# Softmax attention: score products on their head's 32 rows, mask added in the maximum

### Which function is being tuned?

```python
# first layer
scores = jnp.einsum('bhqd,bhkd->bhqk', q, k) * scale + _sliding_mask(S)   # 0 or -1e30
attn = jax.nn.softmax(scores, axis=-1)
y = jnp.einsum('bhqk,bhkd->bhqd', attn, v)
...
# third layer
masked = (qb >= kb) & (idx[None, :] - idx[:, None] - 2 * (kb - qb) >= 1)
scores = jnp.einsum('bqhd,bkhd->bhqk', q, k) * attn_scale[0]
scores = jnp.where(mask[None, None], -jnp.inf, scores)
attn = jax.nn.softmax(scores, axis=-1)
```

### Which lines change?

The maximum pass no longer adds the mask on TensorE: VectorE adds it in the same instruction that takes the maximum, from a float32 table `max_mask` in SBUF. The score products of both passes read only their head's 32 partitions of the key and query tiles, on the array's matching 32 rows (`tile_position`). The zero-filled `k_head` tiles, their GpSimd fills and the placement DMAs are gone; there are four key tiles instead of two. The two passes' pieces now alternate, one of a head in the maximum pass and one of another head in the second pass (`ROW_OF_MAX` permutes the heads of the former so). VectorE issues one `settle`, a semaphore increment, ahead of each maximum inside the loop.

```diff
+    ROW_OF_MAX = [2, 3, 1, 0] if windowed else [3, 1, 0, 2]
+    MASKED = 2 if windowed else 4
...
-        k_st = [sb(f"k_st{i}", [P, CH], F32R) for i in range(2)]
-        k_head = [sb(f"k_head{g}", [P, GH, CH], F32R) for g in range(GROUPS)]
+        k_st = [sb(f"k_st{g}", [P, CH], F32R) for g in range(GROUPS)]
+        max_mask = sb("max_mask", [P, MASKED, P])
...
-                    for r in range(GH):
-                        rows = slice(QUAD * r, QUAD * r + QUAD)
-                        sp.dma_start(k_head[g][rows, r, :].bitcast(F32), k_st[g % 2][rows, :].bitcast(F32)).then_inc(k_placed[g], 16)
...
-                for g in range(GROUPS):
-                    pool.memset(k_head[g][:].bitcast(F32), 0.0).then_inc(zeroed, 1)
...
+                def head_rows(tile, r, a, nb):
+
+                    return tile[QUAD * r:QUAD * r + QUAD, a * P:(a + nb) * P]
...
+                def max_piece(g, s, k):
+
+                    r, slot = max_head(s), max_slots[s % SLOTS]
+                    if k >= len(slot):
+                        return
+                    a, b0, nb, col, u0, nu, mk = slot[k]
+                    mm = pe.matmul(SM[s % 2][:, col:col + nb * P], head_rows(q_st[g % 2], r, a, 1),
+                                   head_rows(k_st[g], r, b0, nb), start=k == 0, stop=k == len(slot) - 1,
+                                   tile_position=(QUAD * r, 0))
+                    if k == len(slot) - 1:
                         mm.then_inc(smax_full, 1)
...
+                    mm = pe.matmul(SE[s % NSE][:, col:col + nb * P], head_rows(k_st[g], r, a, 1),
+                                   head_rows(qm_st[g % 2], r, b0, nb), start=not windowed and k == 0,
+                                   stop=windowed and k == len(slot) - 1, tile_position=(QUAD * r, 0))
...
-                def max_masks(s):
-                    if windowed:
-                        pe.matmul(SM[s % 2][:], net.ident16[:], mask_rows(*MAX_MASK[s % SLOTS]), start=True, stop=False)
-                        return
...
+                    beside = None
+                    if s == 0:
                         for m in ahead_slots:
                             max_slot(c1, g1, m)
-                        exp_wait(c, g, s)
+                    elif len(ahead_slots):
+                        beside = ahead_slots[0]
+                    exp_wait(c, g, s)
+                    if windowed:
                         exp_masks(s)
...
+                    if beside is not None:
+                        max_wait(c1, g1, beside)
+                    for k in range(2):
+                        if beside is not None:
+                            max_piece(g1, beside, k)
+                        exp_piece(g, s, k)
+                    if not windowed:
+                        exp_masks(s)
+                    if beside is not None:
+                        for m in ahead_slots[1:]:
+                            max_slot(c1, g1, m)
...
+                    if not isinstance(i, int):
+                        settle(dve, net)
                     for a, b0, nb, col, u0, nu, mk in slot:
                         used = col + (u0 - b0) * P
-                        last = dve.tensor_reduce(mx[:, GH * g + r, a:a + 1], SM[s % 2][:, used:used + nu * P],
-                                                 AX.X, ALU.max)
+                        first = MASKED - nu if windowed else 0
+                        last = dve.tensor_tensor_reduce(SM[s % 2][:, used:used + nu * P], SM[s % 2][:, used:used + nu * P],
+                                                        max_mask[:, first:first + nu, :].rearrange("p n k -> p (n k)"),
+                                                        1.0, NEG * 2, ALU.add, ALU.max,
+                                                        mx[:, GH * g + r, a:a + 1])
```

More of the change, by code:

```diff
@@ L596, in softmax_attention @@
     if windowed:
-        MASKS, MAX_MASK, EXP_MASK = 6, [(0, 1), (1, 0)], [(4, 0), (3, 1)]
+        MASKS, EXP_MASK = 6, [(4, 0), (3, 1)]
         max_slots = [[(0, 0, 2, 0, 0, 1, [(0, 0)]), (1, 0, 2, 256, 0, 2, [(1, 256), (0, 384)])],
@@ L613, in softmax_attention, with max_head @@
     NSE = 3
+    ROW_OF_MAX = [2, 3, 1, 0] if windowed else [3, 1, 0, 2]
+    MASKED = 2 if windowed else 4
+    def max_head(s):
+        return ROW_OF_MAX[s // SLOTS]
     NV = N // GH
@@ L685, in softmax_attention @@
         A, B = BANK["A"], BANK["B"]
-        masks_loaded, zeroed = sem("masks_loaded"), sem("zeroed")
+        masks_loaded, zeroed, mask_made = sem("masks_loaded"), sem("zeroed"), sem("mask_made")
         full = {b: sem(f"full_{b}") for b in "AB"}
@@ L691, in softmax_attention @@
         split_ready = sem("split_ready")
-        k_placed = [sem(f"k_placed{g}") for g in range(GROUPS)]
         smax_full, smax_read = sem("smax_full"), sem("smax_read")
@@ L712, in _ @@
             def _(sp):
[L713 to L718, removed]
-                    for r in range(GH):
-                        rows = slice(QUAD * r, QUAD * r + QUAD)
-                        sp.dma_start(k_head[g][rows, r, :].bitcast(F32), k_st[g % 2][rows, :].bitcast(F32)).then_inc(k_placed[g], 16)
                 def before():
-                    place(0, 0)
-                    place(0, 1)
+                    pass
                 def body(c, lag, more):
-                    for g in range(GROUPS):
[L729 to L732, removed]
+                    if lag is not None:
+                        norm.sp_save(sp, lag)
                 def after():
@@ L794, in max_wait @@
                         pe.wait_ge(split_ready, 2 * i + 2)
-                        pe.wait_ge(k_placed[g], 16 * GH * (c + 1))
                     if not start(i) or s >= 2:
@@ L818, in max_scores, with exp_piece @@
                         mm.then_inc(smax_full, 1)
-                def exp_scores(g, s):
+                def exp_piece(g, s, k):
                     r, slot = s % GH, exp_slots[s // GH]
[L822 to L826, removed]
-                        mm.then_inc(sexp_full, 1)
@@ L840, in exp_masks @@
+                    a, b0, nb, col, u0, nu, mk = slot[k]
+                    mm = pe.matmul(SE[s % NSE][:, col:col + nb * P], head_rows(k_st[g], r, a, 1),
+                                   head_rows(qm_st[g % 2], r, b0, nb), start=not windowed and k == 0,
+                                   stop=windowed and k == len(slot) - 1, tile_position=(QUAD * r, 0))
+                    if windowed and k == len(slot) - 1:
+                        mm.then_inc(sexp_full, 1)
                 def exp_masks(s):
@@ L852, in max_slot @@
                     max_wait(c, g, s)
[L853 to L858, removed]
+                    for k in range(2):
+                        max_piece(g, s, k)
                 def slots(c, g, s, c1, g1, ahead_slots):
-                    if windowed:
+                    beside = None
+                    if s == 0:
                         for m in ahead_slots:
                             max_slot(c1, g1, m)
-                        exp_wait(c, g, s)
+                    elif len(ahead_slots):
+                        beside = ahead_slots[0]
+                    exp_wait(c, g, s)
+                    if windowed:
                         exp_masks(s)
[L867 to L873, removed]
+                    if beside is not None:
+                        max_wait(c1, g1, beside)
+                    for k in range(2):
+                        if beside is not None:
[6 more added lines that the diff above has]
+                            max_slot(c1, g1, m)
                 def pv_batch(c, g, b):
@@ L1128, in values_last, with split @@
                     dve.tensor_copy(vals[:, :, GH * (GROUPS - 1):, 0:DH], v_last[:]).then_inc(v_ready, 1)
-                def split(e, c, placed=None):
+                def split(e, c, after=None):
                     g, k = int(e[1]), int(e[0] == "K")
                     dve.wait_ge(free["A"], nth("A", e, c) + 1)
-                    if placed is not None:
-                        dve.wait_ge(k_placed[placed[1]], 16 * GH * (placed[0] + 1))
-                    dst = (k_st if k else q_st)[g % 2]
+                    if after is not None:
+                        wait(dve, exp_done, after * N)
+                    dst = k_st[g] if k else q_st[g % 2]
                     dve.scalar_tensor_tensor(out=dst[:], in0=raw_hi[k][:].bitcast(F32), scalar=net.const[:, k:k + 1],
@@ L1141, in maximum @@
                 def maximum(c, g, s):
-                    r, slot = s // SLOTS, max_slots[s % SLOTS]
+                    r, slot = max_head(s), max_slots[s % SLOTS]
                     i = c * GROUPS + g
@@ L1231, in body @@
                             if s == AT_K + 1 and (g < 2 or more):
-                                split(f"K{g2}", c, (c, g))
+                                split(f"K{g2}", c, i - 1)
                             if s == AT_START + 1 and g == 1 and lag is not None:
@@ L1274, in _ @@
```

(8 more changed lines are left out.)

### Where does the old version spend its time?

How to read it: one execution, slowest core, us unless ns; L and a number is a source line. 1 busy time by engine, 2 the same in 40 slices (tenths; PEclk the granted TensorE clock), 3 DMA queues, 4 the chain that set the end, 5 groups by cost and what they waited for, 6 DMA issues and landing times. The chain is left out here.

```text
span 2418.4 us, 38529 instructions
## 1 busy us (share of the span) xinstructions
PE 1941.1 (80%) x11700; PEld 1421.7 (59%) x11700; DVE 1596.1 (66%) x4248; ACT 1261.8 (52%) x2205; POOL 678.9 (28%) x703
## 2 busy tenths in 40 slices
PE   4999999768555999969999999929954877669990
PEld 3777777545433777746666666527742766547770
DVE  4777777479866555557777777636655766546764
ACT  3666656446333544446666666517755222158773
POOL 2000000149513544410011111125651033322663
PEclk9999999889766999979999999959976999879995
DMA  4011101033103445520011101025632000033553
GB/s 135 23 25 26 30 22 26 18 124 156 41 25 89 139 149 183 175 62 19 23 32 31 30 27 31 23 105 197 211 113 82 5 26 26 27 106 118 202 183 109
DMA packets 94094, 191.91 MB, mean 79 GB/s; under 512 B 15372, under 2 KB 54223, under 8 KB 86816
## 3 DMA queue, kind: packets, MB, share of 16 engines
q1 hardware_dynamic: 75712, 142.38, 18.3%
q0 software_dynamic: 18272, 48.21, 6.2%
HBM read 105.04 MB, written 57.72 MB: 67 GB/s over the span
## 5 line engine op out<-in xcount | busy, mean ns | idle before, releaser
L1043 ACT ACTIVATE L_attn_probs<-L_attn_SE 128x384 f32<-128x384 f32 (+1 forms) x640 | 335.2, 534 | 325.7 <-PE L_attn_SE L847 177.2
L1149 DVE TENSOR_REDUCE L_attn_mx<-L_attn_SM 128x1 f32<-128x256 f32 (+3 forms) x1024 | 398.8, 435 | 123.5 <-PE L_attn_SM L814 60.4
L348 POOL TENSOR_TENSOR rstd<-ve,m_half 128x4 f32<-128x4 f32 x48 | 51.9, 1081 | 1085.2 <-DVE ve L342 1085.0
L823 PE MATMUL L_attn_SE<-L_attn_qm_st,L_attn_k_head 128*128 128x256 f32 (+2 forms) x1024 | 322.2, 382 | 4.2 <-DVE L_attn_qm_st L1169 2.0
L814 PE MATMUL L_attn_SM<-L_attn_k_head,L_attn_q_st 128*128 128x256 f32 (+2 forms) x1024 | 311.8, 379 | 9.8 <-DVE L_attn_mx L1149 9.2
L2699 POOL DMA_INDIRECT token_y<-L_ffn_ytok,L_ffn_home x184 | 196.6, 1068 | 212.6 <-DVE L_ffn_ytok L2910 164.2
L2957 DVE TENSOR_TENSOR L_ffn_h_lo<-L_ffn_h,L_ffn_h_hi 128x512 fp32r<-128x512 f32 x216 | 150.4, 696 | 123.9 <-ACT L_ffn_h_hi L2794 119.6
L814 PEld LDWEIGHTS L_attn_SM<-L_attn_k_head,L_attn_q_st 128*128 128x128 f32 x1024 | 192.2, 195 | 56.0 <-DVE L_attn_mx L1149 29.5
L823 PEld LDWEIGHTS L_attn_SE<-L_attn_qm_st,L_attn_k_head 128*128 128x128 f32 x1024 | 189.1, 195 | 36.2 <-ACT L_attn_probs L1043 20.8
L2793 ACT ACTIVATE L_ffn_h<-L_ffn_H,L_ffn_ew 128x512 f32<-128x512 f32 x216 | 149.7, 693 | 107.2 <-PE L_ffn_H L485 100.3
L889 PE MATMUL L_attn_OT<-L_attn_probs,L_attn_vals 128*32 128x256 f32 (+3 forms) x2048 | 150.5, 400 | 1.3 <-ACT L_attn_probs L1043 1.2
(11 more groups left out here) (430 smaller groups left out, 4750.6 us busy)
## 6 DMA issues: line engine op xcount, KB each, us to landing
L_ffn_ew<-split_w SPq DMA_DIRECT2D x47, 1026.5 KB, 5.4
split_w<-es_both POOLq DMA_DIRECT2D x34, 512.0 KB, 4.8
slot_x<-es_zero SPq DMA_DIRECT2D x8, 2080.0 KB, 10.6
L_attn_k_head<-L_attn_k_st SPq DMA_DIRECT2D x256, 64.0 KB, 2.0
L_ffn_wt<-L_ffn_weight_rows SPq DMA_DIRECT2D x8, 2048.0 KB, 7.1
x_tok<-x_new SPq DMA_DIRECT2D x48, 256.0 KB, 2.3
L_ffn_xs<-slot_x SPq DMA_DIRECT2D x46, 260.0 KB, 4.7
es_raw<-in_L_ffn_w POOLq DMA_DIRECT2D x34, 256.0 KB, 4.6
```

The lines of the kernel that those rows point to most:

```text
L823: mm = pe.matmul(SE[s % NSE][:, col:col + nb * P], k_head[g][:, r, a * P:(a + 1) * P], qm_st[g % 2][:, b0 * P:(b0 + nb) * P], start=not wi ...
L1043: act.activation(probs[(g * N + s) % NP][:, lo:hi], SE[s % NSE][:, lo:hi], ACT.Exp).then_inc(exp_done, 1)
L1149: last = dve.tensor_reduce(mx[:, GH * g + r, a:a + 1], SM[s % 2][:, used:used + nu * P], AX.X, ALU.max)
```

### What were the times without the change?

| | |
|---|---|
| time, median of 3 runs | 2411.11 us (2410.69 to 2418.7) |
| profiled execution, its own time | 2420.25 us |
| span of that execution | 2418.4 us |
| TensorE busy over the span | 1941.1 us (80%) |
| VectorE busy | 1596.1 us (66%) |
| ScalarE busy | 1261.8 us (52%) |
| GpSimd busy | 678.9 us (28%) |
| score products of the maximum pass (L814) | 1024, 311.8 us busy, mean 379 ns |
| their maxima on VectorE (L1149) | 1024, 398.8 us busy, mean 435 ns |
| score products of the second pass (L823) | 1024, 322.2 us busy, mean 382 ns |

### Faster or slower?

The kernel now needs 10.0% more time.

The change made the kernel slower: 2654.34 us (median of 4, 2652.62 to 2672.11) against 2414.9 us (median of 4 in the same comparison). The ratio is 1.1002, with a 95% interval of 1.0941 to 1.1062. The profiled execution took 2653.47 us, its span is 2651.7 us.

A forecast was written before the change was run, and what follows sets the result against it. TensorE was taken to bound both changed attention layers, with VectorE next. Savings of 25 us in the first, 42 us in the second of them and 8 us at the start made 75 us, giving 2336 us, range 2265 to 2430.

The forecast's parts named there:

- up to 110 us: Third layer, the second of the two changed: TensorE could lose up to 110 us by the first layer's column count.
- If products on different groups of 32 rows overlap fully, the score columns of a pair halve: First attention layer, paired score products on TensorE: full overlap would save another 50 us at most.
- the prediction's two terms: First layer on TensorE: dropped mask product, about 0.2 us per tile, some 50 us; overlapped score products, another 50 at most.
- VectorE comes next: Both attention layers: VectorE limits TensorE's saving, rising from 244 to about 270 us and from 311 to about 340 us.
- 60 us of new work on it: VectorE's fused maximum in both layers: some 60 ns more for each of 1024 maxima, about 60 us in all.
- 8 us at the start: Start of the first layer: the first masked product's 7.8 us wait for placement copies goes, saving 8 us.
- The rival that the prediction named: Fused maximum costs 150 ns or more extra, or TensorE's clock falls as it idles: about 2445 us; slower given 0.20.

### Why was the prediction wrong?

The prediction was 2336 us, within 2265 to 2430; the kernel took 2654.34 us, 10% more than before.

**The main cause** is TensorE's granted clock: it fell because the score products use a quarter of the array's rows. It went from 1.00 to 0.89 in the first attention layer and from 0.99 to 0.60 in the third, that is, to the level of 1.2 GHz for much of the time. The first layer grew from 410.5 to 454.3 us, the third from 504.5 to 704.3 us, which together is more than the 233 us by which the profiled spans differ. In 20 us of the third layer at the full clock TensorE did 129 products, and in 20 us at half the clock 88. At the former rate the layer would take about 500 us, an estimate: what the change saves in columns is lost again in dearer products, and by this estimate the 200 us are the clock's. That the rows do it, and neither idle time nor VectorE, was shown by runs. With VectorE's part of the change alone and full-row products, the clock was 0.99 and 0.97 and the time that of before (ratio 0.9999, 0.9971 to 1.0027). With the 32-row products alone, at the old order and with the mask products kept, the kernel took 3219.29 us and the third layer ran at 0.50. With one useless full-row product of 512 columns added ahead of each maximum tile the changed kernel became faster, 2596.49 us, at 0.99 and 0.91; with the same product on 32 rows it took 2715.57 us, at 0.85 and 0.63. And with the second pass's mask products moved to 32 rows as well, which takes drains away and leaves part of the mask out, the clock went down to 0.63 and 0.57.

**The step that failed: "up to 110 us" off the third layer, worked out by columns at the full clock.** The prediction counted a streamed column as the same work whatever its rows, and its sum took the clock of 1.00 in the kernel before as a given. The third layer got 200 us longer instead, at a clock of 0.60.

**"If products on different groups of 32 rows overlap fully, the score columns of a pair halve": the mechanism was right, the price left out the gaps.** The two heads' products start within 0.01 us of each other. But where a mask product on full rows stands before them they start 0.32 us behind it, although its columns are 0.21 us at 2.4 GHz, and the next pair of products starts 0.22 us after the first for 0.11 us of columns, on the same rows. A pair of tiles went from 2 x 0.46 us to 0.75 us at the full clock, a saving of 0.17 us; the prediction's two terms, 0.2 us for the mask product and 0.2 us for the overlap, come to more than twice that. A second-pass tile with no partner, three of eight in the first layer, takes 0.74 us where it took 0.46. The prediction did not ask how many tiles have a partner. The 32-row products alone made the first layer 30% dearer per product at the full clock (5.9 instead of 7.8 products per us).

**"VectorE comes next" and 60 us of new work on it: the size was right, and so was the role as long as TensorE's clock held.** VectorE's busy time rose by 21 and 34 us in the two layers. With VectorE's part of the change alone, TensorE was busy 63 us less in the two layers and waited 59 us for VectorE's maxima where it had waited 17, and the time did not change. So dropping the mask product by itself was worth nothing, less than the prediction allowed it. In the changed kernel VectorE waits more than before, since TensorE is slower.

**"8 us at the start": right in kind.** The first layer's score products start 13 us earlier (28.0 instead of 41.2 us); with VectorE's part alone, which keeps the fills and the placement copies, they started at 41.2 us.

**The rival that the prediction named had the clock, but not its cause or its price.** It had the clock fall "as TensorE idles", and gave 2445 us, 34 us above before, with no sum for it; the kernel took 240 us more. TensorE does not idle: it is busy 97% of the third layer, and in a stretch of 20 us it is busy for all 20.00 at a clock of 0.50. The kernel with VectorE's part alone leaves it idle for 11% of the third layer at 0.97. The page "TensorE: Matmul & The Clock Gate" of the Trainium skill says, in Part 1 on the clock gate, that the slow state is the default and that the clock goes by how busy the array has recently been. The two levels agree with this trace. Read as the busy share of a profile, the rule does not: the share was as high as before and the clock stayed low.

What is not settled: no run tells by what quantity the chip judges a product on 32 rows. The zero-filled rows of the kernel before kept the clock up, so non-zero data on all rows of both operands is not needed.

### What carries over to other kernels?

Before you move products from the full array to a part of its rows, look at the granted clock: in a stretch that is bound by TensorE, fewer rows can halve the clock, and then the columns saved are not time saved. Count how many products find a partner on the other rows, and price what stands between them: a mask product with its two score products took 0.74 us with the scores on 32 rows and 0.46 us with all on full rows. Avoiding the change of rows by moving more products to 32 rows is no way out: with the mask products on 32 rows too, the clock of the first layer fell from 0.89 to 0.63 and the kernel took 2694.61 us. Taking a product off TensorE gains nothing either where another engine must then be waited for: with the mask added on VectorE alone the time stayed the same. A busy TensorE in the profile is no sign that its clock is full; the row of the granted clock is.

### What was not expected of the hardware?

- A TensorE shown busy for 20.00 of 20.00 us stays at 1.2 GHz when 25 of its 88 products use 32 rows of 128. Work whose result is thrown away, on full rows, brought the time from 2654 to 2596 us.
- Products with 96 rows of zeros in one operand kept the clock at 1.00, where products that leave those rows out did not.
- The fused add-and-maximum on VectorE is two instructions, of 457 ns for 256 elements and of 142 ns for the read of the result. The page "VectorE: DVE Perf Modes" of the Trainium skill says so for operations with an accumulator output, in its section on two Vector instructions with no wait between them; the trace agrees. Most of the read is hidden: the busy time rose by about 40 ns a maximum, where the plain reduction of 256 elements took 416 ns.
